# Post-norm decoder layer, cross-attention stage: remainders of q and k and the power of the variance on GpSimd, evacuation as f32 on ScalarE, and new orders of work

**Trace summary.** The page is one execution under the profiler, slowest core; times in us unless marked ns, Lnnn a source line. Parts: engine busy times, 40 slices in busy tenths (PEclk is TensorE's granted clock), DMA queues, the critical chain, the costliest instruction groups (busy, mean ns, idle before and its releaser), DMA issues. The chain is left out here.

```text
span 3235.9 us, 77354 instructions
## 1 busy us (share of the span) xinstructions
PE 2841.8 (88%) x21714; PEld 2031.5 (63%) x21714; DVE 2464.0 (76%) x5422; ACT 1715.5 (53%) x3331; POOL 1334.3 (41%) x2306
## 2 busy tenths in 40 slices
PE   4999999999999999985888888888886599899998
PEld 3666666666666666654666666666664244688887
DVE  3778887877787787764788888888786788677776
ACT  2445554545554455443566666666564488444444
POOL 4666666666666666652222222222221244111111
PEclk8999999999999999996888888888887799999999
DMA  6666667766766776635667767776674488555554
GB/s 87 111 114 110 110 111 115 108 110 111 113 111 111 113 110 111 111 61 110 130 132 136 140 135 134 135 142 132 129 137 107 151 304 304 208 195 186 186 186 149
DMA packets 377425, 444.53 MB, mean 137 GB/s; under 512 B 87440, under 2 KB 303632, under 8 KB 377360
## 3 DMA queue, kind: packets, MB, share of 16 engines
q1 hardware_dynamic: 377360, 443.73, 64.5%
HBM read 146.81 MB, written 117.44 MB: 82 GB/s over the span
## 5 line engine op out<-in xcount | busy, mean ns | idle before, releaser
L458 ACT ACTIVATE probs<-bank 128x512 f32<-128x512 f32 (+2 forms) x896 | 488.2, 569 | 413.2 <-PE bank L376 408.1
L503 DVE TENSOR_REDUCE negmax<-bank 128x2 f32<-128x512 f32 (+2 forms) x896 | 553.0, 644 | 154.8 <-PE bank L354 152.5
L1428 PE MATMUL bank_f<-w2q,hq 128*128 128x256 f32 x2048 | 443.7, 380 | 6.8 <-ACT hq L1443 6.8
L1428 PEld LDWEIGHTS bank_f<-w2q,hq 128*128 128x128 f32 x2048 | 390.1, 191 | 60.4 <-ACT hq L1443 7.1
L984 DVE TENSOR_REDUCE negmax<-bank 128x4 f32<-128x480 f32 x512 | 320.2, 647 | 120.7 <-PE bank L800 120.5
L350 PE MATMUL bank<-mask,ident_b 128*128 128x512 bf16 (+2 forms) x896 | 331.5, 370 | 78.5 <-DMA kst<-part2k 53.9
L302 POOL TENSOR_SCALAR_AFFINE_SELECT probs<-probs 124x438 f32<-124x438 f32 (+1 forms) x640 | 347.3, 543 | 78.5
L800 PE MATMUL bank<-kst,qst 96*128 96x120 bf16 x2048 | 213.2, 249 | 149.9 <-DMA qst<-part2q 143.9
L354 PE MATMUL bank<-kst,qst 96*128 96x256 bf16 (+1 forms) x2048 | 332.3, 253 | 0.0
L930 ACT ACTIVATE probs<-bank 120x512 f32<-120x512 f32 x512 | 283.0, 597 | 84.2 <-PE bank L811 83.5
L376 PE MATMUL bank<-qst,kst 99*128 99x256 bf16 (+1 forms) x2048 | 317.0, 254 | 3.8 <-DMA qst<-nmT 3.1
(11 more groups left out here) (170 smaller groups left out, 5438.0 us busy)
## 6 DMA issues: line engine op xcount, KB each, us to landing
hidden_scratch<-hid SPq DMA_DIRECT2D x96, 512.0 KB, 2.7
back<-hidden_scratch SPq DMA_DIRECT2D x96, 512.0 KB, 5.2
x_scratch<-xo SPq DMA_DIRECT2D x128, 256.0 KB, 2.6
qst<-part0q SPq DMA_DIRECT2D x192, 130.0 KB, 3.9
kst<-part0k SPq DMA_DIRECT2D x192, 130.0 KB, 4.4
qst<-part0q SPq DMA_DIRECT2D x192, 128.0 KB, 3.8
xT<-in_xT SPq DMA_DIRECT2D x64, 260.0 KB, 2.8
qst<-part1q SPq DMA_DIRECT2D x128, 130.0 KB, 4.4
```

What stands on the lines that cost most here:

```text
L458: nc.scalar.activation(probs[u][:], e_bank[i % 2][:, 0:nh * cols], ACT.Exp, scale=float(dh) ** -0.5).then_inc(probs_ready, 1)
L503: nc.vector.tensor_reduce(negmax[:, t, h0:h0 + nh], s_bank[i % 2][:, 0:nh * cols].rearrange("p (h k) -> p h k", k=cols), AX.X, ALU.max, ne ...
L1428: last = nc.tensor.matmul(banks[2 + c.parity][:, t * d:(t + 1) * d], hq[j % 2][:, i, t * P:(t + 1) * P], w2q[:, 2 * j + i, :], start=(j + ...
```

**Old kernel.**

- time, median of 3: 3242.18 us (3239.34 to 3243.98)
- the profiled execution: time 3237.61 us, span 3235.9 us
- busy over the span: TensorE 2841.8 us (88%), VectorE 2464.0 (76%), ScalarE 1715.5 (53%), GpSimd 1334.3 (41%)
- granted TensorE clock, whole span: 0.938 of full
- most of the cross-attention (1800 to 2200 us): granted clock: 0.89 and 0.88
- its DMA engines' busy share: 0.71 and 0.70
- the slices of the span with the cross-attention: TensorE 8 tenths, VectorE 8, ScalarE 6, GpSimd 2

**Task.**

```python
q = query.reshape(b, sq, h, d)
kv = key_value.reshape(b, skv, h, d)
qh = jnp.einsum('bshd,hed->bshe', q, wq) + bq
kh = jnp.einsum('bthd,hed->bthe', kv, wk) + bk
vh = jnp.einsum('bthd,hed->bthe', kv, wv) + bv
scores = jnp.einsum('bshd,bthd->bhst', qh, kh) / jnp.sqrt(jnp.asarray(d, qh.dtype))
attn = jax.nn.softmax(scores, axis=-1)
ctx = jnp.einsum('bhst,bthd->bshd', attn, vh)
out = ctx.reshape(b, sq, e)
return out @ wo.T + bo
...
x = _layernorm(x + _L0_xattn_ref(x, ctx_1024, ...), axis=-1)
```

**Patch.** GpSimd takes over the remainders of q and k from VectorE. ScalarE evacuates the projection with its bias into a new f32 tile `full` (two activations, as before), rounds that to part 0 by one more activation, and GpSimd subtracts part 0 from `full`. TensorE's next users of the bank wait for `full` instead of for the remainder. One over the deviation is one tensor_tensor with `pow` on GpSimd, of var and a tile of -0.5; ScalarE's ln and exp and VectorE's three Newton operations go, and the shift stays on VectorE. The four lists are laid out anew, and SyncE issues its transfers in another order.

```diff
@@ -561,10 +561,10 @@
 
-CROSS_PE = """s s x s x2t s e e s q e s e wo e s s e pv v e e pv pv nm pv k"""
-CROSS_ACT = """k x p2k x2t e e q e e p2q e e e e ln nm xo"""
-CROSS_DVE = """tb s s k s norm s t2 peak s q s y s s bn v ta newton"""
-CROSS_POOL = """p3k p3q neg resid"""
+CROSS_PE = """x2t x s s e e s q s e s wo e s pv s e e s pv v e pv e nm pv k"""
+CROSS_ACT = """fk k x2t x e p2k e fq q e e p2q e e e e nm xo"""
+CROSS_DVE = """tb norm t2 s s s s s y s s s bn peak shift v ta"""
+CROSS_POOL = """k p3k q p3q neg rstd resid"""
 
@@ -613,6 +613,7 @@
         rest = [sb(f"rest{'qk'[i]}", [P, dk, width[i]]) for i in range(2)]
+        full = [sb(f"full{'qk'[i]}", [P, dk, width[i]]) for i in range(2)]
         qst = [sb(f"qst{i}", [P, heads, sq], BF16) for i in range(3)]
@@ -629,9 +630,8 @@
         var = sb("var", [P, qt])
-        rstd0 = sb("rstd0", [P, qt])
-        newton = sb("newton", [P, qt])
         rstd = sb("rstd", [P, qt])
+        power = sb("power", [P, qt])
         shift = sb("shift", [P, qt])
@@ -661,6 +661,7 @@
         r1_ready = sem("r1_ready")
+        full_ready = sem("full_ready")
         p2_ready = sem("p2_ready")
@@ -677,8 +678,6 @@
         var_ready = sem("var_ready")
-        rstd0_ready = sem("rstd0_ready")
-        newton_step = sem("newton_step")
         rstd_ready = sem("rstd_ready")
@@ -706,39 +705,43 @@
             def step(ahead, new, front, attend, end, last):
-                if ahead is not None:
-                    a = ahead
-                    lone_wait(sp, ready, n_const, (v_done, a.count(1, -2)))
-                    sp.dma_start(cT[a.slot][:], cT_in[a.n]).then_inc(c_loaded[a.slot], 16)
                 if last is not None:
...
                 if ahead is not None:
-                    lone_wait(sp, ready, n_const, (x_done, a.count(1, -2)), (resid_ready, a.count(1, -2)))
-                    sp.dma_start(xin[a.slot][:], x_in[a.n].rearrange("(p t) e -> p t e", t=qt)).then_inc(x_loaded[a.slot], 16)
+                    a = ahead
+                    lone_wait(sp, ready, n_const, (v_done, a.count(1, -2)))
+                    sp.dma_start(cT[a.slot][:], cT_in[a.n]).then_inc(c_loaded[a.slot], 16)
                 if new is not None:
...
                     place(b, 1, 1)
-                    lone_wait(sp, ready, n_const, (p3_ready, b.count(2, 1)))
-                    place(b, 1, 2)
+                if ahead is not None:
+                    a = ahead
+                    lone_wait(sp, ready, n_const, (x_done, a.count(1, -2)), (resid_ready, a.count(1, -2)))
+                    sp.dma_start(xin[a.slot][:], x_in[a.n].rearrange("(p t) e -> p t e", t=qt)).then_inc(x_loaded[a.slot], 16)
+                if new is not None:
+                    b = new
                     lone_wait(sp, ready, n_const, (p1_ready, b.count(2, 2)))
...
                     place(b, 0, 1)
+                    lone_wait(sp, ready, n_const, (p3_ready, b.count(2, 1)))
+                    place(b, 1, 2)
                     lone_wait(sp, ready, n_const, (p3_ready, b.count(2, 2)))
                     place(b, 0, 2)
-                if last is not None:
-                    lone_wait(sp, ready, n_const, (x2T_ready, o.count(1, 1)))
-                    sp.dma_start(xT_out[o.n], x2T[o.slot][:]).then_inc(xT_stored[o.slot], 16)
                 if front is not None:
...
                                  nmT[:]).then_inc(nm_loaded[f.slot], 16)
+                if last is not None:
+                    o = last
+                    lone_wait(sp, ready, n_const, (x2T_ready, o.count(1, 1)))
+                    sp.dma_start(xT_out[o.n], x2T[o.slot][:]).then_inc(xT_stored[o.slot], 16)
 
@@ -752,6 +755,8 @@
                 pool.wait_ge(ones_set, 2 * i + 2)
+            nc.gpsimd.memset(power[:], -0.5).then_inc(ones_set, 1)
+            pool.wait_ge(ones_set, 7)
             ones = v[0][:, 0, dh:dh + 1].unsqueeze(2).broadcast_to([P, qt, heads])
@@ -763,10 +768,17 @@
                                                 b_o[:].unsqueeze(1).broadcast_to([P, qt, d]), ALU.add).then_inc(resid_ready, 1)
+                    elif kind in ("q", "k") and new is not None:
+                        f = "qk".index(kind)
+                        pool.wait_ge(p1_ready, new.count(2, 2 - f))
+                        nc.gpsimd.tensor_tensor(rest[f][:], full[f][:], part[f][0][:], ALU.subtract).then_inc(r1_ready, 1)
                     elif kind in ("p3q", "p3k") and new is not None:
...
                         nc.gpsimd.tensor_tensor(part[f][2][:], rest[f][:], part[f][1][:], ALU.subtract).then_inc(p3_ready, 1)
+                    elif kind == "rstd" and end is not None:
+                        lone_wait(pool, ready, n_const, (var_ready, end.count(1, 1)), (xo_ready, end.count(2, 0)))
+                        nc.gpsimd.tensor_tensor(rstd[:], var[:], power[:], ALU.pow).then_inc(rstd_ready, 1)
                     elif kind == "neg" and front is not None:
@@ -843,7 +855,7 @@
                         else:
-                            pe.wait_ge(r1_ready, b.count(4, 2))
+                            pe.wait_ge(full_ready, b.count(2, 1))
                         for k in range(dk):
@@ -856,7 +868,7 @@
                         b = new
-                        pe.wait_ge(r1_ready, b.count(4, 4))
+                        pe.wait_ge(full_ready, b.count(2, 2))
                         for k in range(dk):
@@ -887,7 +899,7 @@
                         if new is not None:
-                            pe.wait_ge(r1_ready, new.count(4, 2))
+                            pe.wait_ge(full_ready, new.count(2, 1))
                         else:
@@ -910,18 +922,23 @@
                         nc.scalar.activation(xT[:].rearrange("p k q -> p (k q)"), f_bank[0][:], ACT.Copy).then_inc(xT_ready, 1)
+                    elif kind in ("fq", "fk") and new is not None:
+                        b, f = new, ("fq", "fk").index(kind)
+                        act.wait_ge((q_done, k_done)[f], b.count(1, 1))
+                        wait(act, r1_ready, b.count(2, -f))
+                        for k in range(dk):
+                            ins = nc.scalar.activation(full[f][:, k, :], f_bank[1][:, k * width[f]:(k + 1) * width[f]], ACT.Identity,
+                                                       bias=b_qk[:, 2 * f + k:2 * f + k + 1], scale=1.0)
+                        ins.then_inc(full_ready, 1)
                     elif kind in ("q", "k") and new is not None:
                         b, f = new, "qk".index(kind)
-                        act.wait_ge((q_done, k_done)[f], b.count(1, 1))
+                        act.wait_ge(full_ready, b.count(2, 2 - f))
 
                         wait(act, placed[f][(b.slot + 2) % 3], (b.turn + (1 if b.slot else 0)) * n_placed)
-                        for k in range(dk):
-                            ins = nc.scalar.activation(part[f][0][:, k, :], f_bank[1][:, k * width[f]:(k + 1) * width[f]], ACT.Identity,
-                                                       bias=b_qk[:, 2 * f + k:2 * f + k + 1], scale=1.0)
-                        ins.then_inc(p1_ready, 1)
+                        nc.scalar.activation(part[f][0][:], full[f][:], ACT.Copy).then_inc(p1_ready, 1)
                     elif kind in ("p2q", "p2k") and new is not None:
                         f = ("p2q", "p2k").index(kind)
-                        act.wait_ge(r1_ready, new.count(4, 4 - 2 * f))
+                        act.wait_ge(r1_ready, new.count(2, 2 - f))
                         nc.scalar.activation(part[f][1][:], rest[f][:], ACT.Copy).then_inc(p2_ready, 1)
@@ -929,12 +946,6 @@
                                              scale=float(dh) ** -0.5).then_inc(probs_ready, 1)
-                    elif kind == "ln" and end is not None:
-                        act.wait_ge(var_ready, end.count(1, 1))
-                        wait(act, rstd_ready, end.count(1, 0))
-                        nc.scalar.activation(rstd0[:], var[:], ACT.Ln).then_inc(rstd0_ready, 1)
-                        act.wait_ge(rstd0_ready, end.count(2, 1))
-                        nc.scalar.activation(rstd0[:], rstd0[:], ACT.Exp, scale=-0.5).then_inc(rstd0_ready, 1)
                     elif kind == "xo" and end is not None:
@@ -962,15 +973,7 @@
                 for kind, i in numbered(CROSS_DVE):
-                    if kind in ("q", "k") and new is not None:
-                        b, f = new, "qk".index(kind)
-                        dve.wait_ge(p1_ready, b.count(2, 2 - f))
-                        wait(dve, p3_ready, b.count(2, -f))
-                        for k in range(dk):
-                            nc.vector.scalar_tensor_tensor(rest[f][:, k, :], f_bank[1][:, k * width[f]:(k + 1) * width[f]],
-                                                           b_qk[:, 2 * f + k:2 * f + k + 1], part[f][0][:, k, :],
-                                                           ALU.add, ALU.subtract).then_inc(r1_ready, 1)
-                    elif kind == "v" and new is not None:
```

(10 more changed lines are left out.)

**Outcome.** Change in run time: -2.8%.

The changed kernel takes 3147.82 us (median of 4, 3146.05 to 3159.46) against 3240.76 us for the kernel before (median of 4). The ratio is 0.9724, 95% interval 0.9695 to 0.9752: 93 us faster.

The account below looks back on a forecast made before the run. With no engine saturated, a ring through q's placement was taken to bound cross-attention. Net 1.2 us a batch, plus 0.3, less 0.1, gave 1.4 us by 64 batches, 90 us: 3242 to 3152 us, range 3085 to 3225.

Parts of the forecast that it names:

- The ring of dependences: Cross-attention batch: scores, q matmul, q's parts, last placement, next scores form a closed ring of about 14.8 us.
- 2.0 us come off it between scores and q: TensorE, scores to q matmul: both transposes move into its idle time before the first score, taking 2.0 off 4.3 us.
- 0.8 us go on behind q: Behind the q matmul: ScalarE's further copy of q, about 0.63 us, and GpSimd's remainder, 0.2 us more, together 0.8.
- net 1.2 us: Cross-attention ring, each batch: 2.0 us saved between scores and q less 0.8 us added on the other side.
- The forecast's 0.1 us for that wait: Head of the step: x2t waits for the normalized output and k's evacuation, taking 0.1 us off the gain.
- 0.3 us to a quicker VectorE and a clock that stays high more often: Each batch: VectorE loses q, k and Newton work, and with idle gone the clock stays high; 0.3 us gained together.
- The risk that was named: Slow GpSimd power, and x2t holding every score behind power, shift, output and k's evacuation: about 3280 us; slower 0.13.

**Why the prediction was right, and where its steps were wrong.**

The forecast was 3152 us and the measured time is 3147.82. The ring of dependences that the forecast built on was there, but two terms of its sum were mis-sized by some 0.75 us a batch each, and the errors cancel: that the total came so close was luck. The larger part of the net gain was one that the forecast had nearly left out, the clock.

1. Main cause. In the kernel before, TensorE stood about 2.2 us a batch before the first scores, and behind that wait and a shorter one (0.41 us before x2t) the granted clock fell (0.89 over the stage), so that transposes and scores ran for microseconds at half speed; batches were 14.6 or 16.1 us apart. The change spreads what TensorE waits into pieces of under 1 us (0.47 before a probabilities matmul, 0.75 before the k matmul, 0.82 before the next transposes), and the clock stays at 0.98. Of the 1.47 us that a batch became shorter, 0.92 is TensorE's busy time for the same matmuls and 0.55 its idle time. That the clock is a cause and not only a companion is shown by idle matmuls, whose results nobody reads: five of them in that wait of the kernel before, with all else as it was, take it from 3237.0 to 3167.8 us (clock 1.00), which is 69 us where the whole change gave 93. The Trainium skill, "TensorE: Matmul & The Clock Gate", section "What's actually happening", says that the throttled state is the default and that activity releases it, and lists the two states of 1.2 and 2.4 GHz; the trace agrees as to the two states, with one x transpose at about 273 ns or about 421 ns.

2. The forecast said that a ring sets the time (scores, q matmul, q's three parts, their placing, next scores), that 2.0 us come off it between scores and q and 0.8 us go on behind q, net 1.2 us. The ring was there. All lengths here are means over the batches of 1800 to 2200 us. In the kernel before, q's last part landed 5.2 us after its issue and the first scores started after 5.31. The five idle matmuls left it closed (5.1 and 5.25 us). They took 0.92 us off the stretch from scores to q, where TensorE works, so clock and ring are no rivals: the half speed lengthened the ring. From the kernel before to the new one, scores to q fell from 4.54 to 1.50 us. Of these 3.04 us, 0.92 is what the idle matmuls gave, and the 2.12 that remain are close to the 2.0 forecast. The other side was mis-sized: from q to the issue of its last part it is 5.41 us with the idle matmuls and 6.95 in the new kernel (1.54 on, not 0.8). Besides ScalarE's added rounding, part 1 of q now waits for an exponential ahead of it on ScalarE, and the issue of k's last part stands ahead of q's. In the new kernel this ring no longer binds: q's last part lands 4.2 us after its issue and the first scores start after 5.47, behind the transposes at the head of the step. The forecast's 0.1 us for that wait came out as 0.2.

3. It gave 0.3 us to a quicker VectorE and a clock that stays high more often. This is the term that failed most: in the kernel before, the idle matmuls alone took a batch from 15.36 to 14.29 us in that stretch, 1.07 us and more than three times the term that the clock shared with VectorE. The 0.77 us missing here and the 0.74 us missing behind q cancel.

4. By its sum the order gives the gain and the new arithmetic costs. That was wrong. The new orders with the old arithmetic take 3333.4 us, 3% more than the kernel before, since the transposes at the head then wait 1.46 us for VectorE to read k out of the bank and the clock falls to 0.80. The new arithmetic in the old orders takes 3183.6 us, 1.8% less. It does cost what was said behind q (6.22 us to the issue of q's last part for 5.51), but it gives more back between scores and q (3.59 us for 4.54), where x2t no longer waits for VectorE. What makes the new order worth having is the evacuation through ScalarE with the remainders on GpSimd, by which TensorE gets the bank back after one engine's read and not after two: with these in the new orders, and ln, exp and the Newton step kept, the kernel takes 3220.1 us for 3333.4, and the wait at the head is 0.79 us for 1.46.

5. The removal of the Newton step and of ln and exp was lumped into the same 0.3 us, and the power was only seen as a risk. With these put back alone the kernel takes 3220.1 us, so in the new kernel this part of the change is worth about 72 of the 93 us. The waits were just 0.24 us a batch longer, the batch 1.02 us, as x2t, x and the first scores often ran at half speed. With two idle matmuls in the wait before x2t that kernel takes 3162.1 us, so some 58 of the 72 us are the price of the clock.

6. The risk that was named, x2t at the head of the order holding all scores, is real, but its cause was another. The power takes 0.70 us; what held the head was VectorE's shift, 1219 ns for 128x2 elements, and the v addition and the k matmul behind it. In 62 of 64 batches the shift started while GpSimd's residual add (1.27 us) ran and ended with it. With that add moved ahead, the shift takes 160 ns and the kernel 3099.0 us: the change had given back some 49 us there. The Trainium skill, "SBUF — State Buffer", section "Who interferes with whom", says that a pair of ports which VectorE shares with GpSimd is an exclusive lock, and that a VectorE instruction with two SBUF inputs contends with a GpSimd instruction that reads SBUF; the trace agrees, shift and add ending within 0.01 us of each other (at 2005.53 and 2005.52). In the kernel before, the first operation of the Newton step stood behind the same add in 61 of 64 batches and took 393 ns, so the price was smaller there.

What stays open: how the gain of the new arithmetic alone (54 us) divides. Not all of it is the clock. In its steps at full clock 2.84 us run from scores to q at the least, against 3.61 in the kernel before with the five idle matmuls, also at full clock. Whether the bank that comes free sooner or the lighter load on VectorE made that, nothing was run to tell.

**What to carry to other kernels.**

Price a wait of TensorE not by its length alone: look at the duration of one repeated matmul behind it, and at the granted clock of the stage. Where durations come in two levels, a few idle matmuls in the wait tell what the clock costs and may already be a gain: here five in a wait of 2.2 us gave 69 us, and two in one of 0.8 us gave 58 us. To cut the wait in pieces is no sure cure: the new orders alone had pieces of 1.46 and 1.00 us, and the clock fell to 0.80. Parts of a change that each shorten the same chain must be judged together. And where a tiny VectorE instruction takes about as long as a GpSimd instruction beside it, move the GpSimd one: here the residual add did no such harm once it ran beside VectorE's row maxima, which read a PSUM bank.

**What was not expected of the hardware.**

- With ln, exp and the Newton step put back into the new kernel, TensorE waited a quarter of a microsecond more (1.81 for 1.57 us a batch, in two pieces), and the clock of the stage was 0.91 and 0.92 instead of 0.98 and the batch 15.02 us instead of 14.00. The same kernel has short steps and long steps by turns, so a single step of a timeline doesn't tell it; the distances of all batches do.
- After a wait of 2.19 us in the kernel before, the scores still ran at full speed (0.59 us at 2027.39) and matmuls at half speed came only with x2t at 2029.58 (1.12 us for four); in the step ahead of it they stood right behind the wait (0.98 us at 2012.55).
- A power of 128x2 elements takes 0.70 us on GpSimd, where its own multiplications of 128x32 elements take 0.24 us.
